# Reordered prologue of an attention and FFN layer: norm by token halves, x split straight from PSUM, pair 0's convolution moved into the FFN

## The diff under test

The loop over pairs is left as it is, but for one dummy activation in each second pair. The prologue does this instead:

- the norm's statistics and scales are computed for tokens 0 to 511 and 512 to 1023 in turn, interleaved on DVE;
- the transposed x goes to four PSUM banks of its own, ACT makes the high part from them and DVE the low part by one scalar_tensor_tensor, without the SBUF copy `xr_T`; POOL no longer takes part in it, and its low parts of the first weights wait for the norm's end;
- the gates are computed from the split parts (three float32r matmuls for one of float32);
- the second norm's `xc` is made by ACT from `xr`, instead of by DVE from `acc`;
- DVE empties k1 and v1 first and then builds the convolution's input from the copies;
- the ternary weights are made in three parts instead of two;
- pair 0's convolution runs in four parts between the FFN's first matmuls, and pair 0's first scores stand before the second half's last FFN items;
- x, rms_w and b1 are laid out on the host as the tiles want them; the position table is loaded in two parts, and the convolution weights of pair 2 are loaded earlier; POOL builds its masks later.

```diff
-WARM = 18
+WARM, WARM_HALF, WARM_SPLIT = 23, 2, 3
...
+        xq = [p_sim[0], p_sim[1], p_o, p_pt[0]]
...
-                sp.dma_start(acc[:, 2 * g:2 * g + 2], inp[0, 256 * g:256 * g + 256].rearrange("(b p) c -> p b c", p=P)).then_inc(x_in[g], 16)
-            sp.dma_start(rms_c[:], rms_w.rearrange("(k p) -> p k", p=P), allow_slow_non_contiguous=True).then_inc(rms_in, 16)
+                sp.dma_start(acc[:, 2 * g:2 * g + 2], inp[:, 2 * g:2 * g + 2]).then_inc(x_in[g], 16)
+            sp.dma_start(rms_c[:], rms_w).then_inc(rms_in, 16)
             load_proj(0, 0)
-            sp.dma_start(pos_T[:], pos_d).then_inc(pos_in, 16)
+            sp.dma_start(pos_T[:, 0:1], pos_d[:, 0:1]).then_inc(pos0_in, 16)
             sp.dma_start(w1_s, w1_d).then_inc(w12_in, 16)
             sp.dma_start(w2_s, w2_d).then_inc(w12_in, 16)
-            sp.dma_start(b1_c[:], b1.rearrange("(f p) -> p f", p=P), allow_slow_non_contiguous=True).then_inc(small_in, 16)
+            sp.dma_start(wcomb[:], w_comb.rearrange("(k p) n -> p k n", p=P)).then_inc(comb_in, 16)
+            sp.dma_start(bc_r[:], b_comb.partition_broadcast(P)).then_inc(small_in, 16)
+            sp.dma_start(b1_c[:], b1).then_inc(small_in, 16)
             sp.dma_start(b2_r[:], b2.partition_broadcast(P)).then_inc(small_in, 16)
-            sp.dma_start(bc_r[:], b_comb.partition_broadcast(P)).then_inc(small_in, 16)
-            sp.dma_start(wcomb[:], w_comb.rearrange("(k p) n -> p k n", p=P)).then_inc(small_in, 16)
             load_conv(0, 0)
+            sp.dma_start(pos_T[:, 1:], pos_d[:, 1:]).then_inc(pos_in, 16)
...
+            sp.wait_ge(conv_evac, 1)
+            load_conv(2, 0)
+            load_bias(2, 0)
...
+                if q == 0:
+                    pool.wait_ge(xr_ready, T)
                 split_low(slot, q, 0)
...
+            pool.wait_ge(comb_in, 16)
+            pool.tensor_copy(out=wc_h[:], in_=wcomb[:]).then_inc(comb_split, 1)
+            pool.wait_ge(comb_split, 1)
+            pool.tensor_tensor(out=wc_l[:], in0=wcomb[:], in1=wc_h[:], op=ALU.subtract).then_inc(comb_split, 1)
...
+            pool.wait_ge(emptied[0], pro("k0") // 2 + 1)
+            pool.wait_ge(pos0_in, 16)
+            build(0, 0, 0)
+            pool.wait_ge(emptied[0], pro("v0") // 2 + 1)
+            build(0, 0, 1)
+            pool.wait_ge(small_in, 48)
+            pool.wait_ge(xn_ready, T)
+            b2b = b2_r[:].unsqueeze(1).broadcast_to([P, 2, DIM])
+            for m in range(4):
+                pool.tensor_tensor(out=acc[:, 2 * m:2 * m + 2], in0=acc[:, 2 * m:2 * m + 2], in1=b2b, op=ALU.add).then_inc(b2_added, 1)
+            pool.wait_ge(b2_added, 4)
+            pool.wait_ge(filled[1], pro("q1") // 2 + 1)
+            split_weights(1, 0, 1)
...
-            pool.wait_ge(xr_T_ready, 4)
-            for b in range(2):
-                pool.wait_ge(emptied[b], pro(f"xr{2 + b}") // 2 + 1)
-            for kt in range(KT):
-                pool.tensor_tensor(out=xr_l[:, kt, 512:1024], in0=xr_T[:, kt, 512:1024], in1=xr_h[:, kt, 512:1024],
-                                   op=ALU.subtract).then_inc(x_split[1], 1)
...
-            pe.wait_ge(bd_ready, 4)
-            pe.wait_ge(bd2_ready, 4)
-            pe.wait_ge(conv_in[0], 64)
-            pe.wait_ge(xn_ready, T)
-            for kt in range(KT):
-                conv(0, 16 * kt, 16 * kt + 16)
-                for half in range(2):
-                    item_pro(f"xn{2 * kt + half}", tr4([xc[:, 4 * half + j, kt * P:kt * P + P] for j in range(4)]))
-            conv(0, 32, 48)
-            for b in range(2):
-                pe.wait_ge(emptied[b], pro(f"t{b}") // 2)
-            v_back()
-            conv(0, 48, CBS).then_inc(conv_done, 1)
-            pe.wait_ge(wt_ready, 1)
...
+            warm(WARM)
+            for half in range(2):
+                pe.wait_ge(xr_ready, 4 * half + 4)
+                for kt in range(KT):
+                    tr4([xr[:, 4 * half + j, kt * P:kt * P + P] for j in range(4)])(xq[2 * half + kt]).then_inc(xt_done, 1)
+                warm(WARM_SPLIT if half else WARM_HALF)
+            pe.wait_ge(w_split, 4)
+            for half in range(2):
+                pe.wait_ge(x_split[half], KT)
+                item_pro(f"k{half}", project(1, half))
+            for half in range(2):
+                item_pro(f"v{half}", project(2, half))
+            for half in range(2):
+                item_pro(f"q{half}", project(0, half))
+            pe.wait_ge(wsum, 2)
+            pe.matmul(p_pt[1][:, 0:2], ones[:], wstat[:, 0:2], start=True, stop=True).then_inc(wtot, 1)
+            pe.wait_ge(comb_split, 2)
+            for g in range(2):
+                def f(ps, g=g):
+                    for j in range(4):
+                        parts = [(x, w, kt) for kt in range(KT) for x, w in ((xr_h, wc_h), (xr_h, wc_l), (xr_l, wc_h))]
+                        for n, (x, w, kt) in enumerate(parts):
+                            last = pe.matmul(ps[:, j * 96:(j + 1) * 96], x[:, kt, (4 * g + j) * P:(4 * g + j + 1) * P], w[:, kt],
+                                             start=(n == 0), stop=(n == len(parts) - 1))
+                    return last
+                item_pro(f"g{g}", f)
...
+                    if g == 0 and ft % 4 == 0:
+                        pe.wait_ge(wt_ready, 1 + ft // 4)
+                    item_pro(f"h{g}_{ft}", f)
+                    if g == 0 and ft % 2 == 1:
+                        if ft == 1:
+                            pe.wait_ge(bd_ready, 4)
+                            pe.wait_ge(bd2_ready, 4)
+                            pe.wait_ge(conv_in[0], 64)
+                        m = ft // 2
+                        last = conv(0, 16 * m, 16 * m + 16)
+                        if m == 3:
+                            last.then_inc(conv_done, 1)
+                if g == 1:
+                    for b in range(2):
+                        pe.wait_ge(emptied[b], pro(f"q{b}") // 2 + 1)
+                    sims(0, 0, 0)
...
-            for r in range(2):
-                act.wait_ge(rt_in, r + 1)
-                act.activation(stat[:, 4 + r], stat[:, 2 + r], ACT.Sqrt).then_inc(rt_out, 1)
+            for n, (r, h) in enumerate(((0, 0), (1, 0), (0, 1), (1, 1))):
+                c = slice(4 * h, 4 * h + 4)
+                act.wait_ge(rt_in, n + 1)
+                act.activation(stat[:, 4 + r, c], stat[:, 2 + r, c], ACT.Sqrt).then_inc(rt_out, 1)
+            load_table(ACT.Gelu)
             act.wait_ge(rms_in, 16)
-            for kt in range(KT):
-                ps = item_pro(f"xr{2 * kt}")
-                act.activation(xr_T[:, kt, 0:512], ps[:], ACT.Copy, scale=rms_c[:, kt:kt + 1]).then_inc(xr_T_ready, 1)
-                act.activation(xr_h[:, kt, 0:512], ps[:], ACT.Copy, scale=rms_c[:, kt:kt + 1]).then_inc(emptied[0], 1)
-
-            def abs_sums(n, w_s):
+            for half in range(2):
+                for kt in range(KT):
+                    n = 2 * half + kt
+                    act.wait_ge(xt_done, n + 1)
+                    act.activation(xr_h[:, kt, 512 * half:512 * half + 512], xq[n][:], ACT.Copy,
+                                   scale=rms_c[:, kt:kt + 1]).then_inc(xh_ready, 1)
...
+            abs_sums(0, w1_s, (0,))
             take("k0", 0, item_pro("k0")).then_inc(emptied[0], 1)
+            abs_sums(0, w1_s, (1,))
+            take("v0", 0, item_pro("v0")).then_inc(emptied[0], 1)
             abs_sums(1, w2_s)
-            take("v0", 0, item_pro("v0")).then_inc(emptied[0], 1)
             take("q0", 0, item_pro("q0")).then_inc(emptied[0], 1)
+
+            def layer_normed(b):
+                act.activation(xc[:, b], xr[:, b], ACT.Copy, scale=stat[:, 5, b:b + 1]).then_inc(xn_ready, 1)
+
+            for b in range(4):
+                layer_normed(b)
...
+            def cast(n, w_T, w_s):
+                act.wait_ge(wq_ready, n + 1)
+                act.activation(w_T, w_s, ACT.Copy, bias=-ROUND).then_inc(wt_ready, 1)
+
+            act.wait_ge(filled[1], pro("xn3") // 2 + 1)
+            for n in range(2):
+                cast(n, w1_T[:, :, 512 * n:512 * n + 512], w1_s[:, :, 512 * n:512 * n + 512])
...
+                    if n == 1:
+                        cast(2, w2_T[:], w2_s)
...
-                load_table(ACT.Exp)
...
+            link(bn_stats(0, 4))
+            var_eps(0)
+            last = bn_stats(4, 6)
+            mean_square(0)
+            link(bn_stats(6, 8))
+            var_eps(1)
+            both_scales(0)
+            normed(0)
+            normed(1)
+            mean_square(1)
+            normed(2)
+            normed(3)
+            both_scales(1)
+            for b in range(4, T):
+                normed(b)
...
-                ps = item_pro(f"xr{2 * kt + 1}")
-                dve.tensor_scalar(xr_T[:, kt, 512:1024], ps[:], rms_c[:, kt:kt + 1], None, ALU.mult).then_inc(xr_T_ready, 1)
-                dve.tensor_scalar(xr_h[:, kt, 512:1024], ps[:], rms_c[:, kt:kt + 1], None, ALU.mult).then_inc(emptied[1], 1)
```

(175 more changed lines are left out.)

132 lines of the change are left out of this document (34 added, 98 removed).

## The program it belongs to

```python
xn = layernorm(x)                                    # eps 1e-5
# attention
xr = xn * rsqrt(mean(xn * xn) + eps) * rms_w
q, k, v = split(xr @ w_qkv)                          # 32 heads
ck = einsum('bhnti,hoit->bhno', blocks(k + k_pos), kc_w) + kc_b   # 16 blocks; the same for cv from v
csim = q @ concat(mem_k, ck).T * SCALE; csim = where(ck_seq < cq_seq, -max, csim)
comp = softmax(csim) @ concat(mem_v, cv)
local = causal attention within a window of 128
cw = sigmoid(xr @ w_comb + b_comb)                   # three gates for each head
attn = ((cw0 + cw1) * local + cw2 * comp) @ w_out
# FFN, both weights made ternary
w1q, w2q = clip(round(w / mean(abs(w))), -1, 1)
ffn = gelu(xn @ w1q.T + b1) @ w2q.T + b2
out = x + attn + ffn
```

## Where the time went without the edit

| | |
|---|---|
| time, median of 3 runs | 560.33 us (559.7 to 562.89) |
| the profiled execution, its own time | 557.84 us |
| its span in the profile | 556.1 us |
| busy in the span | PE 520.5 us, DVE 399.3, ACT 292.0, POOL 175.0 |
| PE waits before 90 us: L431 for DVE's norm, L439 for x's split | 5.9 us and 3.8 us |
| PE waits before 90 us: L439 for DVE's copies of k1 and of v1 | 1.0 us and 0.6 us |
| granted clock, 10 to 20 us and 20 to 30 us; each 10 us from 30 to 130 | 0.62 and 0.70; 1.00 |
| last FFN item / first exponential of pair 0 | 84.2 us / 86.03 us |

### One profiled run, no edit

One profiled execution on the slowest core, in us unless ns is written; L12 is line 12 of the kernel. 1 busy time (PEld: TensorE's weight loads), 2 busy tenths in 40 slices (PEclk: granted clock), 3 DMA queues, 4 the chain that ended last, 5 costly groups with the idle time before them and its releaser, 6 DMA issues.

```text
span 556.1 us, 21296 instructions
## 1 busy us (share of the span) xinstructions
PE 520.5 (94%) x8966; PEld 403.8 (73%) x8966; DVE 399.3 (72%) x1242; ACT 292.0 (52%) x844; POOL 175.0 (31%) x236
## 2 busy tenths in 40 slices
PE   4686998899999999999999999999999999999975
PEld 4474876678777777778787778777877777787844
DVE  6766767577676859595968687777767685859574
ACT  1436646538282736465554636373828273746452
POOL 6682001514242322324241515151424232332231
PEclk9599999999999999999999999999999999999989
DMA  8910008735261708080807152443425160700002
GB/s 285 356 64 1 1 2 345 292 139 207 91 255 41 305 13 334 3 340 5 336 10 284 63 227 118 182 166 142 203 99 246 59 287 19 327 4 11 4 2 77
DMA packets 19679, 82.65 MB, mean 149 GB/s; under 512 B 4736, under 2 KB 8960, under 8 KB 11008
## 3 DMA queue, kind: packets, MB, share of 16 engines
q1 hardware_dynamic: 19584, 81.29, 37.4%
HBM read 80.24 MB, written 1.05 MB: 146 GB/s over the span
## 4 chain that ended last, share of the span: by engine, by line
PE 83%; DVE 8%; issue 5%; ACT 2%; DMA 1%; POOL 0%; SPq 0%; DVEq 0%; ACTq 0%
PE bank L439 24%; PE bank L457 11%; PE bank L574 11%; PE bank L604 11%; PE bank L542 7%; PE bank L564 6%; PE bank L594 3%; DVE turned_o L1051 2%; PE bank L448 2%; PE bank L586 2%; PE bank L625 2%; PE bank L522 1%; PE bank L631 1%; PE bank L509 1%; DVE xr_xn L891 1%
## 5 line engine op out<-in xcount | busy, mean ns | idle before, releaser
L392 POOL TENSOR_TENSOR prob_pad<-prob_pad,rloc 128x384 f32<-128x384 f32 (+1 forms) x128 | 99.7, 800 | 300.5 <-DVE rloc L1040 299.3
L775 ACT ACTIVATE prob_pad<-s_neg,ncol 128x192 f32<-128x192 f32 (+1 forms) x256 | 112.1, 440 | 50.2 <-DVE ncol L1009 49.3
L1009 DVE CUSTOM_DVE_ANT_0 s_neg<-bank,mask_l 128x192 f32<-128x192 f32 (+1 forms) x256 | 74.3, 346 | 21.1 <-PE bank L542 19.5
L911 DVE TENSOR_TENSOR kvb<-bank,pos_T 64x512 f32<-64x512 f32 x124 | 85.2, 687 | 3.6 <-PE bank L439 0.8
L439 PE MATMUL bank<-xr_h,pw_h 128*128 128x512 f32 x192 | 80.8, 421 | 5.4 <-issue 3.8
L1046 DVE TENSOR_TENSOR acc<-acc,bank 128x512 f32<-128x512 f32 x64 | 44.0, 687 | 49.5 <-PE bank L604 49.5
L439 PE MATMUL bank<-xr_l,pw_h 128*128 128x512 f32 x192 | 75.9, 395 | 0.0
L439 PE MATMUL bank<-xr_h,pw_l 128*128 128x512 f32 x192 | 75.5, 393 | 0.0
L457 PE MATMUL bank<-conv_w,kvb 128*32 128x64 f32 x4096 | 71.8, 221 | 2.4 <-issue 2.3
L457 PEld LDWEIGHTS bank<-conv_w,kvb 128*32 128x32 f32 x4096 | 60.7, 110 | 16.6 <-issue 15.2
L791 ACT COPY turned_o<-bank 128x512 f32<-128x512 f32 (+1 forms) x112 | 57.6, 560 | 18.1 <-PE bank L574 12.7
(11 more groups left out here) (157 smaller groups left out, 823.2 us busy)
## 6 DMA issues: line engine op xcount, KB each, us to landing
conv_w<-in_conv_dram SPq DMA_DIRECT2D x64, 1024.0 KB, 9.7
proj_w<-in_proj_dram SPq DMA_DIRECT2D x16, 384.0 KB, 3.4
raw<-in_w_dram SPq DMA_DIRECT2D x2, 1024.0 KB, 10.9
out_w<-in_L_attn_w_out_dram SPq DMA_DIRECT2D x16, 128.0 KB, 2.1
acc<-in_L_attn_inp_dram SPq DMA_DIRECT2D x4, 256.0 KB, 3.6
pos_T<-in_pos_dram SPq DMA_DIRECT2D x1, 1024.0 KB, 7.8
out_dram<-acc SPq DMA_DIRECT2D x4, 256.0 KB, 2.2
conv_b<-in_bias_dram SPq DMA_DIRECT2D x16, 16.0 KB, 12.2
```

The costliest lines, as they stand in the source:

```text
L392: pool.tensor_tensor(out=prob[:, b % 4, :, lo:KW], in0=prob[:, b % 4, :, lo:KW], in1=rloc[:, b].unsqueeze(2).broadcast_to([P, 2, KW - lo]) ...
L775: act.activation(prob[:, b % 4, h, lo:KW], s_neg[:, b % 2, h, lo:KW], ACT.Exp, bias=ncol[:, b, h:h + 1], scale=-1.0, accum_out=lsum[:, b, ...
L911: dve.tensor_tensor(out=kvb[r, :, c:c + NB // 2], in0=ps[r, :].rearrange("p (n t) -> p t n", t=CBS), in1=pos, op=ALU.add).then_inc(bd2_rea ...
L1009: ins = dve.tensor_tensor_reduce(out=s_neg[:, b % 2, h, lo:KW], in0=p_sim[h][:, (b % 2) * 256 + lo:(b % 2) * 256 + KW], in1=mask_l[:, 1 if ...
```

## Forecast, written ahead of the run

The prologue was taken as bound by a chain over DVE, ACT and PE, not TensorE's work. Terms 5.3 + 1.4 + 1.7 - 1.8 + 2.6 - 1 + 2.3 = 10.5 us off 560.3 gave 550 us, between 545.5 and 555.

## On the chip

New time over old: 0.9848, so faster.

The changed kernel takes 552.54 us (552.05 to 553.6, median of 4 runs) against 561.13 us for the kernel before on the same chip: a ratio of 0.9848, 95% interval 0.9813 to 0.9883. That is 8.6 us off. The profiled executions differ by less, spans of 556.1 and 551.2 us; the one of the kernel before, at 557.84 us, is shorter than all 27 of its timed executions on record (558.62 to 563.2 us), so the spans understate the gain. The traces explain 4.9 us of it. The granted clock points to where the other 3.7 may lie: on one chip the kernel before took from 559.47 us at a mean granted clock of 0.984 to 562.1 us at 0.973, and its profiled execution had 0.984; but no trace of one of the longer executions was kept, so this stays open.

The account below looks back on a forecast made before the run.

Parts of the forecast that it names:

- An earlier first projection: Prologue: first projection starts near 17.4 us instead of 22.74, 5.3 us earlier, with the last normed block staying near 15.1.
- The full clock in the projections: Prologue's first projection: six to seven matmuls at the full clock's step instead of a lowered one save about 1.4 us.
- No more waits for k1 and v1: Prologue: evacuating k1 and v1 before building from them removes PE waits of 1.0 and 0.6 us plus spill: 1.7 us.
- The gates: Prologue's gates: 48 matmuls at the same step take 5.3 us instead of 3.54 for 32, a loss of 1.8 us.
- The second norm and the FFN's start: Second norm's turning and weight cast lose four convolution parts, 2.6 us off; FFN starts near 40, 9.2 us sooner.
- The convolution within the FFN: FFN: the convolution's 4.1 us return there, mostly hidden, for a net loss of 1 us.
- mostly under GELU and the splits: FFN: most of the convolution's 4.1 us falls where GELU and the splits already leave PE idle.
- Pair 0's head start: Pair 0 begins with first scores and exponentials done; PE's 1.96 us wait and some after it go: 2.3 us.
- The loop over pairs: Main loop after the prologue, about 470 us: it keeps its order and so its time.
- The named way to be slower: Projections and first FFN half: low clock costs some 73 matmuls 0.2 us more each, about 566 us; slower at 0.02.

## Looking back

### Why the prediction was right, and which of its terms were not

The forecast was 550 us, between 545.5 and 555, from 560.3: 10.3 us off. Measured were 8.6 us off, 552.54 us against 561.13 (ratio 0.9848, 0.9813 to 0.9883). The main cause is the split of x into its high and low part straight from PSUM: the first projection starts 7.2 us earlier, and 5.5 of these lie between the last normed block and it. With this split alone put back to the kernel before's form the first projection started 5.2 us later, the kernel took 559.53 us, 0.9984 of the kernel before (0.996 to 1.0008), and the whole gain was gone. "Right" holds for the total, though, and not for the sum behind it: in the traces the change was 5.5 us ahead at pair 0's first outputs and 4.9 at the end, about half of the forecast. Term by term:

- **An earlier first projection: direction right, undersized.** Forecast 17.4 us instead of 22.74, so 5.3 us; it came at 15.56, so 7.2. The step that failed was that the norm would keep its last block near 15.1 us; it ended at 13.34. A normed block took 0.57 us on DVE before (eight in 4.53) and 0.35 after (four in 1.38); POOL, which before worked in SBUF through most of that stretch, now waits for its end. The traces suggest that contention was the reason; no run isolates it. The other 5.5 us, from the last normed block to the projection (7.7 before, 2.2 after), are the split.
- **The full clock in the projections: right.** Forecast 1.4 us. The first twelve projection matmuls took 3.03 us, against 4.52 before.
- **No more waits for k1 and v1: wrong, and of the other sign.** DVE was to empty the PSUM bank first and to build the convolution's input from the copy, so that TensorE gets the bank sooner. Forecast 1.7 us saved. Instead of waits of 1.0 and 0.6 us there were 1.75 and 0.98. DVE's builds from the SBUF copy took 4.19 us for two; with the builds from PSUM put back they took 1.41, and the kernel 549.2 us against 552.54, a ratio of 0.9802 (0.9773 to 0.983), whose interval overlaps the change's. The prediction counted the bank that is freed sooner and forgot what the build then reads from: a build took 0.7 us from PSUM, 1.1 from SBUF while POOL was idle (in the kernel with the split put back), and 2.1 from SBUF beside POOL.
- **The gates: undersized.** Forecast 5.3 us for 48 matmuls, at the step of before; they took 6.92, since the clock fell to its lower level in their midst. With the clock up, as in the kernel with the builds from PSUM, they took 5.41.
- **The second norm and the FFN's start: too hopeful.** Forecast 9.2 us of lead at the first FFN matmul; it was 5.6. By stages: from the first projection to the gates 0.5 us were saved instead of the forecast 3.1 (waits and clock); the gates cost 3.4 instead of 1.8; and from the gates' end to the first FFN matmul 1.3 were saved instead of 2.6 (9.3 us, 10.5 before), the whole of that stage at the lower clock. The 7.2 us of the first term less these give 5.6.
- **The convolution within the FFN: undersized.** Forecast a net loss of 1 us. From its first matmul to pair 0 the FFN stage took 39.8 us instead of 36.3, so 3.5 us more. 1.7 of these are eight matmuls at the lower clock (3.78 against 2.04 us). With the convolution alone put back, pair 0 started 2.1 us earlier in the trace, though the FFN started 1.5 us later, and the clock was up again before 40 us instead of at 48. Its time, 550.92 us, has the same ratio to the kernel before as the change (0.9845 and 0.9848), so this cost is a reading of traces. The step that failed was "mostly under GELU and the splits": in the second norm's stage the convolution filled waits that stayed empty when it left, and in the FFN TensorE had less room than its waits of before suggested.
- **Pair 0's head start: undersized.** Forecast 2.3 us. From its first projection to its first outputs it took 24.3 us instead of 27.8: 3.5 us. With the scores alone put back, the wait of 2.1 us returned, a short fall of the clock behind it made twelve matmuls take 4.24 us instead of 2.75, and the kernel took 556.85 us.
- **The loop over pairs: right.** From pair 0's first outputs to the end it took 442.8 us before and 443.5 after.

So the undersized first and last terms (7.2 and 3.5 us instead of 5.3 and 2.3) made up for only part of what the terms between them lost, and the traces' 4.9 us lie below the forecast's range of gains (5.3 to 14.8). That the timed 8.6 came near 10.3 is in part luck: the timed executions of the kernel before (median 561.13 us) were longer than the profiled one (557.84), on which the sum was worked out. The longer ones mostly had a lower mean granted clock (on one chip from 0.984 at 559.47 us to 0.973 at 562.1), but where they lost their time no trace shows. The named way to be slower, a clock that stays low through the projections and the first FFN half, came true in part: the clock fell, later and for some 17 us, after the projections were done.

The Trainium skill (SBUF — State Buffer, section "SBUF: two separate sides") says that a DVE operation with two SBUF inputs and a GpSimd (POOL) operation that reads SBUF take their shared port in turn, each for a whole instruction. The runs agree in direction: a build of 64x512 took 2.18 us from SBUF and 0.69 from PSUM, both beside POOL's builds, and 1.1 from SBUF with POOL idle; and POOL's own two from v0 took 3.98 us instead of 2.81.

### What to carry to other kernels

In a serial prologue count the passes and handoffs from the last input to the first matmul: the shorter split there was worth all of this change. Of the two TensorE blocks that were moved, the first scores were worth some 3.6 us in the trace and the convolution cost about 2, and the timed runs make neither size firm. Add up the sum against a trace, too, and not only against the time: here the time came out near while several terms had missed. Before work is moved from a stage with waits into a denser one, ask what TensorE's clock will do in the stage that it leaves. And before an operand's source is moved from PSUM to an SBUF copy to free a bank sooner, price the slower read itself (1.1 instead of 0.7 us for a build here) and look at what POOL reads at that moment (2.1).

### What the runs showed of the hardware

The clock fell without idleness just ahead. With 39 small matmuls put in its waits TensorE was busy for all of 20 to 32 us, yet the granted clock went from 1.00 to 0.50 just after 30 us, in the midst of the 48 gate matmuls of 96 columns, as it did at 31 us without them. With the builds from PSUM the same 48 matmuls ran whole at the upper level (5.41 us), and the fall came only near 40 us, behind a stretch of waits (TensorE busy for 0.94 us of the 4 from 36 to 40). Its windows:

```profile
36.00:40.00 4.00, 0.94 (x18) 0.63 (x16) 3.01 (x4) 0.63 (x2) 3.65 (x5) 0.96 0.00 0
40.00:44.00 4.00, 2.44 (x6) 1.98 (x7) 3.95 (x4) 2.70 (x4) 3.75 (x5) 0.50 0.00 0
```

But that execution had another low stretch before, between 12 and 16 us. What decides this was not found. The low stretch also differed in length: some 17 us with the change, and 7 with the builds from PSUM and where convolution or small matmuls ran in it. So an estimate at one clock level should carry both.
